# Edge scores of a graph attention layer: where TensorE turns the one-hots of the next group

**Profiler page.** The page is one execution under the profiler, slowest core; times in us unless marked ns, Lnnn a source line. Parts: engine busy times, 40 slices in busy tenths (PEclk is TensorE's granted clock), DMA queues, the critical chain, the costliest instruction groups (busy, mean ns, idle before and its releaser), DMA issues. The chain is left out here.

```text
span 4547.7 us, 44876 instructions
## 1 busy us (share of the span) xinstructions
PE 3737.5 (82%) x14565; PEld 2048.9 (45%) x14565; DVE 2412.7 (53%) x3523; ACT 1085.3 (24%) x2552; POOL 2020.0 (44%) x1879
## 2 busy tenths in 40 slices
PE   6978879899809988285685899999999856999993
PEld 6864334444405544253563444444444443444441
DVE  8752368888867766502113777777777430010101
ACT  0121012222200000111210555555555320000000
POOL 2767755555427776475774344444444101000002
PEclk9999889999959999597898999999999868999996
DMA  2010145555557777352212232232333133321302
GB/s 76 3 40 2 28 108 156 156 158 155 139 114 220 222 214 176 99 160 72 62 10 60 75 90 83 86 89 83 87 89 83 41 139 119 115 107 74 122 26 78
DMA packets 242056, 456.40 MB, mean 100 GB/s; under 512 B 103047, under 2 KB 113631, under 8 KB 241646
## 3 DMA queue, kind: packets, MB, share of 16 engines
q0 software_dynamic: 120000, 305.04, 26.1%
q1 hardware_dynamic: 121902, 149.31, 10.1%
HBM read 399.69 MB, written 53.76 MB: 100 GB/s over the span
## 5 line engine op out<-in xcount | busy, mean ns | idle before, releaser
L2259 PE MATMUL edges_sum_p<-edges_msg,edges_hot 128*125 128x512 f32 x1408 | 618.8, 592 | 1.6 <-DVE all_XT L2137 1.6
L1668 PE MATMUL moe_up_p<-moe_xt,moe_W 128*128 128x512 f32 (+1 forms) x1280 | 500.7, 552 | 1.1 <-ACT moe_xt L1692 1.1
L169 POOL DMA_INDIRECT rec<-sent_recs,sent_place x330 | 401.4, 1217 | 198.2 <-issue 101.5
L2052 POOL DMA_INDIRECT edges_rows_g<-T,edges_idx x352 | 413.9, 1176 | 155.4 <-issue 86.1
L983 POOL DMA_INDIRECT scores_xl<-XL,scores_recs x360 | 356.7, 991 | 274.6 <-DVE scores_linear L1009 162.9
L169 POOL DMA_INDIRECT rec<-sent_recs,all_place x320 | 383.7, 1199 | 207.6 <-issue 99.7
L1116 POOL DMA_INDIRECT gat_xl<-XL,gat_recs x360 | 347.3, 965 | 215.6 <-issue 106.6
L1393 PE MATMUL sums_sum_p<-gat_xl,sums_hot 128*125 128x512 f32 x720 | 402.0, 652 | 40.3 <-issue 38.3
L2259 PEld LDWEIGHTS edges_sum_p<-edges_msg,edges_hot 128*125 128x125 f32 x1408 | 257.3, 188 | 300.8 <-issue 300.8
L1668 PEld LDWEIGHTS moe_up_p<-moe_xt,moe_W 128*128 128x128 f32 x1280 | 244.1, 191 | 258.6 <-issue 249.7
L1081 PE MATMUL scores_z_p<-scores_xl,all_ident 128*128 128x512 f32 x540 | 301.1, 640 | 64.3 <-ACT scores_hot_t L1040 60.1
(11 more groups left out here) (413 smaller groups left out, 6144.1 us busy)
## 6 DMA issues: line engine op xcount, KB each, us to landing
moe_W<-in_L_ffn_W SPq DMA_DIRECT2D x16, 1024.0 KB
moe_W<-in_L_ffn_w_gate SPq DMA_DIRECT2D x8, 2048.0 KB, 7.9
moe_W<-in_L_ffn_w_up SPq DMA_DIRECT2D x8, 2048.0 KB, 12.6
moe_W<-in_L_ffn_w_down SPq DMA_DIRECT2D x8, 2048.0 KB, 18.0
moe_rows<-moe_zeros SPq DMA_DIRECT2D x1, 8192.0 KB, 24.8
all_XN<-moe_rows SPq DMA_DIRECT2D x8, 1024.0 KB, 13.9
moe_y<-moe_y_sb SPq DMA_DIRECT2D x8, 1024.0 KB, 19.6
scores_xl<-XL,scores_recs POOLq DMA_INDIRECT x360, 3.7
```

What stands on the lines that cost most here:

```text
L169: self.nc.gpsimd.indirect_dma_start(out=self.dram[:, :], out_offset=IndirectOffsetOnAxis(ap=self.place[:, j:j + 1], axis=0), in_=self.recs ...
L1668: mm = nc.tensor.matmul(up_p[w][f % 2][:, 0:cap], W1[b][w][:, kc, f * P:(f + 1) * P], xt[:, kc], start=(kc == 0), stop=(kc == KC - 1))
L2052: nc.gpsimd.indirect_dma_start(out=rows_g[:, b, q, :], out_offset=None, in_=table[:, :], in_offset=IndirectOffsetOnAxis(ap=idx[:, b, q:q + ...
L2259: last = nc.tensor.matmul(sum_p[0:TR, part * 512:(part + 1) * 512], hot[:, b, q], msg[:, b, q, F1 + part * 512:F1 + (part + 1) * 512], sta ...
```

**Timings so far.**

| | before |
|---|---|
| median of 3 runs, us (lowest, highest) | 4549.64 (4540.4, 4550.06) |
| profiled execution, us | 4549.61 |
| its span, us | 4547.7 |
| PE busy | 3737.5 us, 82% |
| DVE busy | 2412.7 us, 53% |
| ACT busy | 1085.3 us, 24% |
| POOL busy | 2020.0 us, 44% |
| 700 to 900 us: PE, DVE, ACT, POOL busy | 179.88, 176.27, 59.16, 115.15 us of 200 |
| 700 to 900 us: granted clock of TensorE | 1.00 |

**Computes.**

```python
x_l = (x @ W_l).reshape(n, H, C)                  # H, C = 8, 64
x_r = (x @ W_r).reshape(n, H, C)
m = jax.nn.leaky_relu(x_l[src] + x_r[dst], negative_slope=0.2)
alpha = jnp.einsum('ehc,hc->eh', m, att)
amax = jax.lax.stop_gradient(jax.ops.segment_max(alpha, dst, num_segments=n))
ea = jnp.exp(alpha - amax[dst])
...
```

**Modification.** The call of `turn(n + 1)` moves from behind the loop over the quarters into it: it is now made once the first half of group n (quarters 0 and 1) is done, ahead of the second. The instructions are the same in number and form, and so are their waits and the order on the other engines.

```diff
                         if q % HQ == HQ - 1:
                             last.then_inc(z_done, 1)
-                    if n + 1 < G0:
-                        turn(n + 1)
+                        if q == HQ - 1 and n + 1 < G0:
+                            turn(n + 1)
```

**Predicted.** The prediction took a two-group loop over VectorE, ScalarE and TensorE to bound the edge scores; 0.31 us of transposes, 0.155 us a group over 90 groups, gave 4549.6 + 14 = 4563 us, range 4553 to 4572.

**Effect.** Run time stayed within half a per cent, up by 0.23%.

| | before | after |
|---|---|---|
| median, us (11 runs each) | 4548.62 | 4559.5 |
| profiled execution, us (span) | 4549.61 (4547.7) | 4551.53 (4549.7) |
| ratio to before, 95% interval | | 1.0023, 1.0013 to 1.0032 |

The account below looks back on a forecast made before the run.

Parts of the forecast that it names:

- the wait for the score closes the loop: Edge scores: VectorE, ScalarE and TensorE form a closed loop, 7.58 + 6.12 = 13.70 us from score to score two groups later.
- each loop spans two groups: Edge scores: 0.31 us added to TensorE's group lengthens a group by 0.155 us, 90 groups by 14 us.
- The size of the turn: TensorE, between its start and the second half's end: four transposes add 0.31 us, bounds 0.2 and 0.44.
- what the change removes was hidden: Edge scores: the turn, 905.86 to 906.30 us, isn't on the loop; TensorE would wait for ScalarE anyway.
- the loop over the score: Edge scores: the loop over VectorE, ScalarE and TensorE, 13.70 us for two groups, sets the pace, not the turn.
- The strongest way to faster: Edge scores: if the turn releases ScalarE's copy and ScalarE could begin sooner, VectorE's 6.12 us sets the pace, about 4484 us.
- ScalarE's order: Edge scores: the one-hots' copy stands behind the first half's copy, so turning earlier lets it start no earlier.

**Why the prediction was right in time, and where a step of it missed.**

**The main cause of the 10.5 us.** Before and after, ScalarE may not copy the first half of a group until VectorE has scored the group two before it, because there are only two buffers. That wait closes a loop over two groups: VectorE's score, ScalarE's copy of the first half, its copy of the turned one-hots, TensorE's next group, VectorE's add, and the score of the group two on. The change put the turn (the four transposes) inside TensorE's group, hence inside the loop: from TensorE's start to VectorE's add 5.93 us became 6.16, and the loop went from 13.70 to 13.93 us. Half of 0.23 us in some 88 steps is 10 us; the stage grew by 9.7 us and the kernel by 0.23%. With a second set of four transposes at the same place the loop grew by another 0.22 us and the stage by 9.9 us, while four more matmuls behind the turn at the group's end changed nothing (ratio 0.9992, 0.9980 to 1.0004).

**Forecast: slower, 4563 us. Right in direction; measured 4559.5.** The forecast read it so: the wait for the score closes the loop, each loop spans two groups, so what is added to TensorE's group counts by half. That held: 0.23 us in the loop lengthened the stage by 9.7 us, and the second set of transposes, 0.22 us more, by 9.9 us, where the full amount in each of 90 groups would have been 20.

**The size of the turn was taken too large.** The forecast took 0.31 us, the four weight loads, and so 14 us. The turn adds 0.23 us: in the changed kernel its loads begin at 913.70 and the first load of the next matmuls at 913.93, before the 0.31 us are over. The Trainium skill, "TensorE: Matmul & The Clock Gate", section "Part 4: PE-mode transpose", gives about 275 ns for one bfloat16 transpose within a kernel, most of it access latency. This case's records show 222 ns for one, below that; and four in a row add only 0.23 us together, 0.06 us each.

**The step that missed: "what the change removes was hidden", as the loop over the score alone set the pace.** It didn't. A second loop was tied with it in the kernel before: TensorE's group, the turn, ScalarE's copy of the turned one-hots, TensorE's next group, 6.85 us. The kernel before shows that loop alone in its first two groups, which have no score to wait for: ScalarE waits 1.66 us for the turn, and TensorE's groups start at 646.68 and 653.53, 6.85 us apart. With a third buffer, which takes the wait for the score away and leaves the turn at the end, the kernel took 4550.61 us (ratio 1.0000, 0.9986 to 1.0013): the groups stayed 6.85 us apart, and ScalarE now sat idle 1.66 us until the turn released it. The loop over the score, by the changed kernel's 13.93 less 0.23, takes 13.70 us in the kernel before, twice 6.85; no run measured it there by itself. The change did open the loop over the turn; nothing came of it, as the other stood at the same length and had just been made longer. That the missed step left the forecast of the time whole was luck: with a loop over the score shorter than twice 6.85 us, opening the other would have counted.

**The strongest way to faster was priced near what came, but only half of its condition held.** The forecast said that if the turn releases ScalarE's copy and ScalarE could begin sooner, the kernel would take 4484 us. The turn did hold that copy; but ScalarE could not begin sooner, as it stood at the wait for the score. With both, the change and a third buffer, the kernel took 4495.09 us (ratio 0.9878, 0.9855 to 0.9901), and VectorE's round set the pace. The 11 us missing to 4484 come from that round: 6.12 us was counted from the start of the add to the end of the score, while two rounds without idle start 6.25 us apart. 0.13 us in 90 groups is 12 us.

**ScalarE's order was read rightly.** The forecast held that an earlier turn lets the copy of the one-hots start no earlier because it stands behind the first half's copy. With the turn between the halves and that copy moved ahead, the kernel took 4541.22 us (ratio 0.9980, 0.9970 to 0.9990), and the loop fell from 13.93 to 13.50 us.

**A gap that repeats.** The Trainium skill, "Perfetto Trace Analysis", section "Identifying Performance Opportunities", says that a gap that repeats through a stretch on the engine that should be saturated can mean too few buffers. TensorE's idle of 0.68 us in each group was such a gap. The runs agree by half: the third buffer alone brought nothing (ratio 1.0000), and moving the turn alone cost 0.23%; the two together brought 1.2%.

**What to carry to other kernels.**

When an engine shows idle time in each round, follow the waits until they close, and add up each loop with the number of rounds that it spans; an engine that shows no idle ahead of an instruction may be held there by a second loop of the same length, which shows only when the first is opened. Here the tie could be read beforehand, at the start of the stage, where the first groups had no score to wait for: there ScalarE plainly waited for the turn, its copy came 0.48 us after the turn's first load, as it did later without any idle, and the groups were already 6.85 us apart. A move that opens one of two tied loops earns nothing, and costs what it puts on the other; try it together with what opens the second, such as one more buffer.

**What was not expected of the hardware's behaviour.**

The changed kernel's groups don't come at an even pace: ScalarE's copies of the first half start 7.67 and 6.26 us apart in turn. With eight transposes between the halves it is 7.89 and 6.26 us, and with the one-hots copied first VectorE's closing scores are 7.25 and 6.25 us apart. A reading that fits, and that no run tests by itself: each loop runs through every second group, so two of them run side by side, and nothing forces them to stand half a loop apart; the shorter step is as short as VectorE's round without idle, 6.25 us. The mean is what counts, 6.96 us in the changed kernel. A single pair of neighbours would have told the wrong period. In the kernel before, and with the third buffer or the four more matmuls added to it, both steps were 6.85 us; the loop over the turn, which spans one group, would keep them even.
